# Attention and FFN block on one core: the last stage's numerators loaded inside the head loop, and the last head normalised by TensorE transposes

### What does this kernel compute?

```python
# B, S, D, H, HD = 4, 1024, 128, 16, 8
def attn(x, w_in, w_gate, b_gate, amplitudes, sharpness, offsets):
    k, v, q = split(x @ w_in)                        # 16 heads of width 8
    scores  = q @ k.T * HD**-0.5 + bias(idx_k - idx_q, head)
    out     = softmax(scores) @ v                    # (b, s, h * HD)
    a, g    = split(out @ w_gate + b_gate)
    return a * sigmoid(g)
def ffn(x, weight, bias):                            # x and weight quantised to fp8, one scale each
    return bfloat16(fp8(x) @ fp8(weight).T * scales + bias)
x = x + attn(layernorm(x), ...)
x = x + ffn(layernorm(x), ...)
```

### What was edited?

`num` moves to `v_all`, whose last reader is the copy of the last head's values. In the loop's last step SyncE loads heads 0 to 13 there, ahead of the inverses and the store of head 14, and head 14 when it is stored. The inversion of denominators (`RECIPROCAL`) comes two groups earlier in each head. The last head takes another way: TensorE transposes it (8 tiles) so that denominators lie beside numerators, VectorE inverts and multiplies, TensorE transposes back, VectorE and ScalarE copy to `last_rows`, and four DMAs on two queues move that into `num`. The scale chain of the FFN weight is now behind these transposes, 10 warming matmuls (`WARM_GATE`) replace 48, the gate products wait for each batch row on its own, and the `gate` and `expo` buffers move into `pbuf`.

```diff
@@ -50,11 +50,11 @@
 DPG = 3
 
 WARM_START = 26
-WARM_GATE = 48
+WARM_GATE = 10
 SETS = 4
 LAG = 2
 DPH = DPG * TB
-RECIPROCAL = 5
+RECIPROCAL = 3
 ROW = 64
 
 
@@ -723,6 +723,7 @@
         sp_ready = sem("sp_ready")
         z_ready = sem("z_ready")
         p_ready = sem("p_ready")
+        num_in = [sem(f"num_in{b}") for b in range(B)]
 
         GPH = TB
         def copy_half(eng, p, c):
@@ -751,6 +752,10 @@
         def unit(k):
 
             return 2 * (k % 2)
+
+        num_all = v_all[:, :, :].rearrange("p n d -> p (n d)")
+        num = [num_all[:, cols(b)] for b in range(B)]
+        EARLY = (H - 2) * HD
 
         def send_denominators(eng, p):
 
@@ -819,7 +824,18 @@
                     send_denominators(eng, 0)
                     with eng.If(i < NH2 - 1):
                         load(i * 2 + 2, 0)
+                    with eng.If(i > NH2 - 2):
+
+                        eng.wait_ge(vst_in, H)
+                        eng.wait_ge(o_stored[0], 16 * B * NH2)
+                        eng.wait_ge(o_stored[1], 16 * B * NH2)
+                        for b in range(B):
+                            eng.dma_start(num[b][0:EARLY, :], o_dram[b, 0:H - 2]).then_inc(num_in[b], 16)
                     normalise_and_store(i * 2, 0, i)
+
+                eng.wait_ge(o_stored[0], 16 * B * (NH2 + 1))
+                for b in range(B):
+                    eng.dma_start(num[b][EARLY:EARLY + HD, :], o_dram[b, H - 2]).then_inc(num_in[b], 16)
 
             @block.gpsimd
             def _(eng):
@@ -990,15 +1006,14 @@
                 copy_half(eng, 1, 1).then_inc(o_ready[1], 1)
 
 
-            num = [pbuf[:, b, :] for b in range(B)]
+            expo = big[:, 0:NTOK]
             PAIR = 2
             NP = NT // PAIR
             PB = NP // B
-            gate = o_sbs[:, :, :].rearrange("p a (n c) -> p (a n) c", c=PAIR * D)
+            gate = pbuf[:, 4:6, :].rearrange("p a (n c) -> p (a n) c", c=PAIR * D)
             NG = 8
             xn2 = splitf[:, 0:NTOK].rearrange("p (n d) -> p n d", d=D)
             xn2T = splitf[:, NTOK:2 * NTOK]
-            expo = v_all[:, :, :].rearrange("p n d -> p (n d)")
             x8T = kb[0][:, :].bitcast(BF16)
             yb = kb[1][:, :].bitcast(BF16)
             w8T = sb("w8T", [P, D], BF16)
@@ -1007,13 +1022,20 @@
             amax = sb("amax", [P, B + 2], F32)
             srow = sb("srow", [1, 8], F32)
             scol = sb("scol", [P, 4], F32)
+            inv = sb("inv", [P, TB, B], F32)
+            lastT = sb("lastT", [P, TB, B * HD], F32)
+            last_rows = sb("last_rows", [B * HD, S], F32)
             brow = sb("brow", [1, D], F32)
             GRAIN = 2.0 ** 20
             LEAST = 1.5 * 2.0 ** 14
             NORM, TURN = 5, 7
             VT = 5
 
-            num_in = [sem(f"num_in{b}") for b in range(B)]
+            lastT_ps = sem("lastT_ps")
+            lastT_inv = sem("lastT_inv")
+            lastT_ready = sem("lastT_ready")
+            last_ps = sem("last_ps")
+            last_ready = [sem(f"last_ready{c}") for c in range(2)]
             gated = sem("gated")
             sig_ready = sem("sig_ready")
             prod_ready = sem("prod_ready")
@@ -1044,8 +1066,13 @@
             out_ready = sem("out_ready")
             outv_ready = sem("outv_ready")
             out_stored = sem("out_stored")
+            HT = TB // 2
             out_t = out.rearrange("b (n p) d -> p (b n) d", p=P)
 
+            def load_last(eng, b):
+
+                eng.dma_start(num[b][P - HD:P, :], last_rows[HD * b:HD * b + HD, :]).then_inc(num_in[b], 16)
+
             def y_banks(b):
 
                 return banks((4, 6, 2, 0)[b], 2)
@@ -1053,30 +1080,10 @@
 
             @block.sync
             def _(eng):
-                def load_num(b):
-                    eng.dma_start(num[b][0:P - HD, :], o_dram[b, 0:H - 1]).then_inc(num_in[b], 16)
-
-
-                eng.wait_ge(o_ready[0], H + 1)
-                eng.wait_ge(o_ready[1], H + 1)
-                send_denominators(eng, 1)
-                eng.wait_ge(o_stored[0], 16 * B * (NH2 + 1))
-                eng.wait_ge(o_stored[1], 16 * B * NH2)
-                load_num(0)
-                eng.wait_ge(inv_ready[1], NH2)
-                eng.dma_start(r_dram[1].rearrange("b (j c) -> (b j) c", c=B * S // P), dc[1][:, :])\
-                   .then_inc(inv_out[1], 16)
-                load_num(1)
-                eng.wait_ge(inv_out[1], 16 * NH2)
-
-                r = r_dram[1]
-                eng.dma_start(rd[:, :], bass.AP(tensor=r.tensor, offset=r.offset, ap=[[S, B], [0, P // B], [1, S]]))\
-                   .then_inc(rd_in, 16)
-                load_num(2)
-                load_num(3)
-                eng.wait_ge(o_norm, H)
-                for b in range(B):
-                    eng.dma_start(num[b][P - HD:P, :], o_sb[1][32 * b:32 * b + HD, :]).then_inc(num_in[b], 16)
+                eng.wait_ge(last_ready[0], 1)
+                eng.wait_ge(last_ready[1], 1)
+                for b in (0, 1):
+                    load_last(eng, b)
                 for b in range(B):
                     if b < 2:
                         eng.wait_ge(out_ready, b + 1)
@@ -1118,8 +1125,6 @@
             @block.tensor
             def _(eng):
 
-                eng.transpose(ps[:, 4, 0:P], wffn[:, :], ident[:, :]).then_inc(wT_ps, 1)
-
                 def spread_maximum(col, bank, n):
 
                     eng.wait_ge(amax_ready, n + 1)
@@ -1128,21 +1133,28 @@
                     eng.matmul(ps[:, bank, 256:258], ones_row[:, :], srow[:, 2 * n:2 * n + 2],
                                start=True, stop=True).then_inc(scol_ps, 1)
 
+                for c in range(2):
+
+                    eng.wait_ge(o_ready[c], H + 1)
+                    for n in range((1 - c) * HT, (2 - c) * HT):
+                        last = eng.transpose(banks(0, 2)[:, n * P:(n + 1) * P], o_sb[1][:, n * P:(n + 1) * P],
+                                             ident[:, :])
+                last.then_inc(lastT_ps, 1)
+                eng.transpose(ps[:, 4, 0:P], wffn[:, :], ident[:, :]).then_inc(wT_ps, 1)
+
+                eng.wait_ge(lastT_ready, 1)
+                for n in range(TB):
+                    last = eng.transpose(banks(2, 2)[0:B * HD, n * P:(n + 1) * P], lastT[:, n, :], ident[:, :])
+                    if n % HT == HT - 1:
+                        last.then_inc(last_ps, 1)
                 spread_maximum(B + 1, 5, 0)
-
-                eng.wait_ge(o_ready[0], H + 1)
-                eng.wait_ge(o_ready[1], H + 1)
 
                 for _ in range(WARM_GATE):
                     eng.matmul(ps[:, 0, :], zeros[:, 0:P], zeros[:, :], start=True, stop=True)
 
                 def gate_products(j):
-                    if j == 0:
-                        eng.wait_ge(num_in[0], 32)
-                    if j == PB:
-
-                        for b in range(1, B):
-                            eng.wait_ge(num_in[b], 32)
+                    if j % PB == 0:
+                        eng.wait_ge(num_in[j // PB], 48)
                     if j >= 4:
                         eng.wait_ge(prod_ready, j - 3)
                     for m in range(PAIR):
@@ -1201,6 +1213,12 @@
 
             @block.scalar
             def _(eng):
+                eng.wait_ge(last_ps, 2)
+                eng.activation(last_rows[:, HALF:S], ps[0:B * HD, 3, :], ACT.Copy).then_inc(last_ready[1], 1)
+                eng.wait_ge(last_ready[0], 1)
+                eng.wait_ge(last_ready[1], 1)
+                for b in (2, 3):
+                    load_last(eng, b)
                 eng.wait_ge(scol_ready, 1)
                 eng.activation(wv[:, :], ps[:, 4, 0:P], ACT.Copy, scale=scol[:, 2:3]).then_inc(wv_ready, 1)
 
@@ -1292,16 +1310,23 @@
 
                 eng.tensor_reduce(amax[:, B + 1:B + 2], wffn[:, :], AX.X, ALU.max, apply_absolute_value=True)\
                    .then_inc(amax_ready, 1)
+
+                turned = banks(0, 2).rearrange("p (n b d) -> p n b d", n=TB, b=B)
+                eng.wait_ge(lastT_ps, 1)
+                eng.reciprocal(inv[:, :, :], turned[:, :, :, HD]).then_inc(lastT_inv, 1)
+                eng.wait_ge(lastT_inv, 1)
+                eng.tensor_tensor(lastT[:, :, :].rearrange("p n (b d) -> p n b d", b=B), turned[:, :, :, 0:HD],
+                                  bass.AP(tensor=inv[:, :, :].tensor, offset=inv[:, :, :].offset,
+                                          ap=[list(inv[:, :, :].ap[0]), [B, TB], [1, B], [0, HD]]),
+                                  ALU.mult).then_inc(lastT_ready, 1)
+                eng.wait_ge(last_ps, 1)
+                eng.tensor_copy(last_rows[:, 0:HALF], ps[0:B * HD, 2, :]).then_inc(last_ready[0], 1)
                 scales(B + 1, 5, 0)
-                eng.wait_ge(den_in[1], 16 * NH2)
-                eng.reciprocal(dc[1][:, :], dc[1][:, :]).then_inc(inv_ready[1], 1)
                 eng.wait_ge(wv_ready, 1)
                 chain(eng, exponents(wv[:, :], wexpo[:, :]))
```

(2 more changed lines are left out.)

### What did one profiled run look like?

The page is one execution under the profiler, slowest core; times in us unless marked ns, Lnnn a source line. Parts: engine busy times, 40 slices in busy tenths (PEclk is TensorE's granted clock), DMA queues, the critical chain, the costliest instruction groups (busy, mean ns, idle before and its releaser), DMA issues.

```text
span 667.8 us, 12697 instructions
## 1 busy us (share of the span) xinstructions
PE 606.4 (91%) x4011; PEld 166.2 (25%) x4011; DVE 566.7 (85%) x691; ACT 548.4 (82%) x599; POOL 105.8 (16%) x95
## 2 busy tenths in 40 slices
PE   6892699999999999999999999999999998599775
PEld 2441122222222222222222222222222222234432
DVE  5973599999999999999999999999999996114776
ACT  2862599999999999999999999999999997011353
POOL 5740600010110101010110101010101101013412
PEclk8897599999999999999999999999999999855855
DMA  9136460525335261615244351615153401500004
GB/s 211 65 95 140 137 135 18 134 50 106 76 79 114 48 131 26 137 37 125 62 93 94 64 123 36 134 25 133 45 117 65 89 9 22 147 8 0 0 1 126
DMA packets 30175, 54.44 MB, mean 82 GB/s; under 512 B 9561, under 2 KB 21214, under 8 KB 29022
## 3 DMA queue, kind: packets, MB, share of 16 engines
q1 hardware_dynamic: 29870, 53.97, 36.0%
q10 hardware_dynamic: 288, 0.26, 0.1%
HBM read 43.86 MB, written 9.18 MB: 79 GB/s over the span
## 4 chain that ended last, share of the span: by engine, by line
ACT 37%; issue 31%; PE 11%; DVE 5%; DMA 3%; ACTq 1%; POOL 1%; DVEq 0%; SPq 0%
ACT pbuf L969 16%; ACT split L969 15%; PE ps L1151 4%; ACT pbuf L977 3%; PE ps L892 3%; ACT split L977 2%; PE ps L867 2%; DMA rd<-r_scratch 2%; DVE kb L1372 1%; PE ps L1153 1%; DVE split L1367 1%; PE ps L876 1%; ACTq L968 1%; PE ps L1165 1%; ACT o_sbs L733 1%
## 5 line engine op out<-in xcount | busy, mean ns | idle before, releaser
L926 DVE TENSOR_TENSOR pbuf<-ps,t 128x1024 f32<-128x1024 f32 x192 | 232.5, 1223 | 20.0 <-PE ps L867 15.4
L926 DVE TENSOR_TENSOR split<-ps,t 128x1024 f32<-128x1024 f32 x192 | 229.4, 1217 | 12.9 <-PE ps L867 7.3
L969 ACT ACTIVATE pbuf<-pbuf 128x1024 f32<-128x1024 f32 x192 | 207.2, 1260 | 19.8 <-DVE pbuf L926 19.6
L867 PE MATMUL ps<-qb,kb 64*128 64x512 f16 x1024 | 184.0, 390 | 22.1 <-SPq L793 14.8
L969 ACT ACTIVATE split<-split 128x1024 f32<-128x1024 f32 x192 | 202.5, 1268 | 1.1 <-DVE split L926 1.0
L892 PE MATMUL ps<-pbuf,vst 128*32 128x512 f32 x1024 | 137.2, 608 | 0.0
L892 PE MATMUL ps<-split,vst 128*32 128x512 f32 x1024 | 136.0, 604 | 1.0 <-ACT split L977 1.0
L867 PEld LDWEIGHTS ps<-qb,kb 64*128 64x128 f16 x1024 | 48.4, 93 | 308.7 <-DVE pbuf L926 113.9
L876 PE MATMUL ps<-t64s,ident 128*64 128x512 f16 x512 | 80.6, 395 | 0.0
L977 ACT ACTIVATE split<-ps 128x1024 f32<-128x1024 f32 x64 | 78.6, 1228 | 0.0
L977 ACT ACTIVATE pbuf<-ps 128x1024 f32<-128x1024 f32 x64 | 78.2, 1222 | 0.0
(11 more groups left out here) (134 smaller groups left out, 359.1 us busy)
## 6 DMA issues: line engine op xcount, KB each, us to landing
t<-g_scratch SPq DMA_DIRECT2D x16, 960.0 KB
kb<-k_scratch SPq DMA_DIRECT2D x120, 64.0 KB
t64s<-gh_scratch SPq DMA_DIRECT2D x16, 248.0 KB
t64s<-gl_scratch SPq DMA_DIRECT2D x16, 248.0 KB
qb<-q_scratch SPq DMA_DIRECT2D x60, 64.0 KB
x_sb<-in_L_attn_x SPq DMA_DIRECT2D x4, 512.0 KB, 7.6
q_scratch<-split SPq DMA_DIRECT2D x8, 256.0 KB, 3.4
k_scratch<-split SPq DMA_DIRECT2D x8, 256.0 KB, 3.7
```

The costliest lines, as they stand in the source:

```text
L867: last = eng.matmul(ps[:, u + c, :], kb[p][rows, keys], qb[p][rows, b * HALF:(b + 1) * HALF], start=True, stop=True)
L926: eng.tensor_tensor(slot(g, b), banks(unit(k), 2), t128[p][:, t * P:t * P + S], ALU.add).then_inc(z_ready, 1)
L969: eng.activation(buf, buf, ACT.Exp).then_inc(p_ready, 1)
```

### How fast was the old version?

| | |
|---|---|
| median of 3 runs | 670.9 us (669.48 to 678.66) |
| profiled execution, its own time | 669.6 us |
| its span | 667.8 us |
| busy in the span | PE 606.4, DVE 566.7, ACT 548.4, POOL 105.8 us |
| mean granted TensorE clock | 0.916 of full speed |

### Did it help?

New time over old: 0.956, so faster.

The changed kernel takes 643.0 us, median of 4 runs (641.87 to 643.61), against 671.0 us for the kernel before (median of 4, 669.48 to 678.66); the ratio is 0.956, 95% interval 0.949 to 0.963. Its profiled execution took 643.6 us with a span of 641.8 us. The mean granted clock rose from 0.916 to 0.94.

What follows compares the result with a forecast made beforehand. VectorE and ScalarE bind the loop, a DMA chain its end, and TensorE's fallen clock slows the gate stage. Saving 12.9 us of wait and about 12 us of stage from 671.0 gives 646; predicted 647 us, 8 in 10 within 641 to 661.

Steps and rivals of the forecast that it cites:

- a shorter wait between the head loop and the gate stage: Between last copy and gate stage: all DMA hops but one leave the chain, stage starts near 572.5 us, saving 12.9 us.
- a gate stage at 2.4 GHz instead of 1.2 GHz: Gate stage: TensorE at 2.4 GHz throughout makes it about 31 us instead of 43.6, saving about 12 us.
- a lasting fall of the clock: Gate stage: if TensorE's clock falls and stays down, only the shorter wait is saved, giving 658 to 660 us.
- the clock stays up: Last head's new chain: gaps under 2 us each keep TensorE's clock; this or recovery by warming held likelier than not.
- the warming matmuls bring it back: Before the gate stage: ten warming matmuls, 2.2 us in all, restore a fallen clock; the alternative to no fall.
- The chain ahead of the ten: After the last copy: transposes, inversion, product, scale chain and engine hops before the warming matmuls, reckoned at 4.9 us.
- the gate stage at the full clock: Gate stage at 2.4 GHz: 26 us for TensorE, 28 with two sets of transposes, about 31 with VectorE.
- nearly as loaded: Gate stage: VectorE's load, close to TensorE's, lengthens the stage from 28 to about 31 us.
- the change adds nothing to VectorE and ScalarE in the loop: Head loop: VectorE and ScalarE bind and get no added work; early loads go out while DMA engines are nearly idle.
- The way to a slower kernel: Head loop: VectorE waits for denominators, about 1.5 us in each of 16 heads, and the clock falls: 682 us; slower 0.02.

### Why was the prediction right, and where its steps missed?

The prediction was 647 us, in 641 to 661; measured were 643.0 us. It said that the change saves twice: a shorter wait between the head loop and the gate stage (12.9 us), and a gate stage at 2.4 GHz instead of 1.2 GHz (about 12 us). Both are there, 11.9 and 15.3 us.

**Main cause: TensorE's clock in the gate stage.** Warming matmuls, whose result nobody reads, keep TensorE busy in the wait before the gate stage. Before the change, TensorE ended the 48 it had at 577.1 us and was idle until 585.4; the granted clock fell to 0.50, and the gate stage took 43.6 us. In the changed kernel the warming matmuls run right up to the stage, the clock is 1.00 in it, and it takes 28.3 us. It is the clock in the stage and what TensorE does just ahead of it that decide this, not the moved buffers or the new waits. The kernel before with 84 warming matmuls in place of 48, and no part of the change, has a stage of 28.4 us and takes 653.7 us. The changed kernel without warming matmuls has one of 43.2 us and takes 656.7 us. In the eight kernels profiled the stage has only these two lengths, 28.3 to 28.4 us and 43.2 to 43.9 us, whatever buffers, loads and chain go with it. What was forecast for a lasting fall of the clock, 658 to 660 us, is near the 656.7 us of the changed kernel without warming.

The Trainium skill says in "TensorE: Matmul & The Clock Gate", section "What's actually happening", that the throttled state is the default and activity releases it. The trace agrees for the warming matmuls, behind which the clock came back at 574.6 us. It does not for the gate products, which kept TensorE busy for 30.00 of 30 us at 0.50. The same section puts the cost of the ramp to the full clock under 1% of a typical kernel's span. Here the slow stretch did not end by the stage's own products and cost 15.3 us of 671, or 2.3%; the measurement decides.

**Second cause: the wait, 20.0 to 8.1 us.** Two changes make it up: the numerators loaded inside the loop (early loads), and the last head normalised by transposes in place of DMAs that carry denominators and inverses. With early loads and the old DMA chain the wait was 15.5 to 16.0 us, so early loads alone take 4.0 to 4.5 us of it. With the loads behind the loop and the transposes it was 12.2 us, so the transposes alone take 7.8 us. With both and no warming it was 6.2 us, 13.8 less, so the two together take 1.5 to 2 us more than the sum of each alone. In the changed kernel the slowed warming matmuls bring the wait to 8.1 us. Most of the old chain was its own hops and not the loads beside them: with the loads gone from beside it, it kept 15.5 of 20.0 us, and the spread of the inverses over partitions still took 7.9 to 8.3 us of 10.7.

**Missed: "the clock stays up" in the chain.** The prediction took it as likelier than not that gaps under 2 us keep the clock, or that the warming matmuls bring it back. The first did not happen in the profiled execution: the clock fell near 571.2 us. The second did, and the ten matmuls took 4.0 us instead of 2.2. The chain alone does not fix where the clock falls. It is the same in four kernels profiled, and the fall came 4.6 us after the last copy in the changed kernel, 4.0 us after it with the loads behind the loop and 40 warming matmuls, but 7.2 us after it without warming and 13.5 us after it with the loads behind the loop and 20 of them, in these two in the stage itself. What decides this no run shows. The chain ahead of the ten took 4.2 us where 4.9 was reckoned, so the stage started 8.1 us after the last copy and not 7.1.

**Mis-sized: the gate stage at the full clock.** The prediction had 28 us for TensorE and raised it to 31 for VectorE, which is "nearly as loaded". It measured 28.3 us. VectorE's load did not lengthen the stage, and that is the largest part of the 4 us by which the forecast was too high: the stage saved 3.3 us more than forecast, the wait 1.0 us less.

**Missed, small: the loop.** The prediction said that the change adds nothing to VectorE and ScalarE in the loop. In the profiled executions the loop ended 1.2 us later than before. There is a stall of VectorE of 1.4 us in it near 530 us, where TensorE waited 1.3 us for a head's DMA. Six of the kernels profiled carry the inversion two groups earlier, and their loops ended between 563.7 and 567.1 us, so 1.2 us is within their spread. Whether moving the inversion adds to it was not tried by itself. The way to a slower kernel that the prediction named, VectorE waiting for the denominators in every head, 1.5 us each, did not come: in the changed kernel's loop no wait of VectorE ended on a DMA, and the loop's length changed by 1.2 us, not 24.

### What carries over to other kernels?

Before a stage bound by TensorE, look at the granted clock in it and at how long the engine idled just before it. Work made up for warming has to reach up to the first real matmul. The 48 of the kernel before ended 8.3 us early, and 20 in the changed kernel with its loads behind the loop ended 3.4 us early: both stages were slow. Ten that ended on time took 1.8 us of wait and gave 15 us of stage. TensorE kept its clock over an idle 0.6 us behind 65 of them, and lost it with 2.0 us behind the short transposes of the chain; nothing between was tried. A count that just suffices is fragile: where the clock fell differed between kernels with the same chain, and a warming matmul took 0.22 us where it had not fallen and 0.40 on average where it had. A shorter chain should be judged with the clock the same on both sides: the kernel with its loads behind the loop, the transposes and 20 warming matmuls took 16.5 us more than the whole change in the profiled executions (660.1 against 643.6), though the wait was only 4.1 us longer.

### What did the runs show of the hardware?

The clock did not come back by the stage's own work. With gate products alone TensorE was busy 30.00 of 30 us at a granted clock of 0.50. In each of the four kernels with a slow stage it rose 2.7 to 4.1 us after the start of the first eight back-to-back transposes of the stage, which begin at 617.78 us in the kernel before. There the clock rose near 620.5 us. In the changed kernel without warming they start at 602.22 us, and the window from 603 to 606 us shows the clock at 0.57. That the transposes are the reason is not shown. Where TensorE had been busy until the stage, the same products kept the clock at 1.00 to its end; where it had idled for 2.0 or 3.4 us right before the stage and the clock was still up, the first tile still ran at 2.4 GHz, and then the clock fell under way.

A DMA that reads four rows of 4 KB and writes each to 32 partitions (512 KB) held 0.24 of the 16 DMA engines and moved 86 GB/s, where the four loads of 480 KB, in the changed kernel with its loads behind the loop and 20 warming matmuls, held 0.97 and moved 241 GB/s:

```profile
568.00:572.00 4.00, 3.94 (x19) 1.97 (x20) 1.40 (x7) 1.65 (x2) 0.00 (x0) 1.00 0.97 241
```

The Trainium skill, "DMA: Bandwidth & Descriptors", section "Rules for kernel authors", says that an outermost dimension of c under 16 confines a DMA to at most c engines. The source here has an outermost dimension of 4, and the measured quarter agrees with it.
